# Latent attention: three absorbed products per head pair, with repeated rows moved by transfers

## The edit

Only the three unshifted products are made. The rows of the shifted weights, and those of the middle tile that each head needs, are the same numbers in other rows: ten transfers within SBUF per pair (`MOVES`) put them into a new buffer `wm`, and the scores read it. The zero-filled halves of `wkrT` go, and so do three of the five ScalarE copies of the turned weights. The output weights product goes from between the shared and the own scores of the first half to behind the own scores of the second half, from bank 5 to bank 7, and its two copies move with it. The loads of its weights, and then the moves, come behind the shift rows in SyncE's queue.

```diff
...
                                                  c.mla.wkv, c.mla.wo)
-        wrT, wkrT = sb("wrT", [P, 6, P]), sb("wkrT", [P, 2 * CTX])
-        wr = sb("wr", [P, 2, 2, 3, R])
+        wrT, wkrT = sb("wrT", [P, 3, P]), sb("wkrT", [P, CTX])
+        wr, wm = sb("wr", [P, 2, 3, R]), sb("wm", [P, 2, 4, R])
         mp = sb("mp", [P, 2, 2, DT, 2 * DCQ], F32R)
...
         xp_hi, xp_lo = c.counter("at_in3"), c.counter("at_in4")
-        zeroed, tern = c.counter("at_m5"), c.counter("at_m4")
+        zeroed, tern, wm_in = c.counter("at_m5"), c.counter("at_m4"), c.counter("at_m6")
         w_a, w_k, w_n, tab_in = c.mla.w_a, c.mla.w_k, c.mla.w_n, c.mla.tab_in
...
-        EV = 5
+        EV = 2
         TILE_ORDER = (1, 0, 2)
-        WR_SLOTS = ((0, 2), (1, 4), (5, 3))
+        MOVES = ((0, 0, 0, 96, 32), (0, 32, 1, 0, 64), (0, 96, 0, 0, 32),
+                 (1, 0, 1, 0, 64), (1, 64, 0, 32, 64), (2, 0, 2, 32, 64), (2, 64, 1, 64, 64),
+                 (3, 0, 2, 96, 32), (3, 32, 1, 64, 64), (3, 96, 2, 0, 32))
         QB_BANKS = (0, 1, 2, 3, 0, 1)
         S_BANKS = (2, 3, 0, 1)
-        TURN_BANK, NW_BANK = 5, 5
+        TURN_BANK, NW_BANK = 5, 7
         TERMS3 = ((0, 0), (0, 1), (1, 0))
...
                     sp.dma_start(kLt[0:CTX, :].bitcast(F32), kLL[0:CTX, :].bitcast(F32)).then_inc(k_copied.sem, 16)
+                def move_weights(p):
+                    sp.wait_ge(wr_done.sem, p + 1)
+                    for to, row, tile, first, count in MOVES:
+                        sp.dma_start(wm[row:row + count, p % 2, to, :], wr[first:first + count, p % 2, tile, :])\
+                            .then_inc(wm_in.sem, 16)
...
                     if p == 0:
+                        move_weights(0)
                         copy_keys()
                     copy_queries(p, 0)
+                    copy_queries(p, 1)
+                    sp.wait_ge(mt.sem, 2 * p + 1)
+                    send_shifts(sp, 0, 1)
                     if p + 1 < PAIRS:
...
                         c.mla.load_n(sp, p + 1)
-                    copy_queries(p, 1)
-                    sp.wait_ge(mt.sem, 2 * p + 1)
-                    send_shifts(sp, 0, 1)
+                        move_weights(p + 1)
...
                 def table(k):
...
-                pool.memset(wkrT[:, :], 0.0).then_inc(zeroed.sem, 1)
+                pool.memset(kLt[CTX:CTX + 2, :].bitcast(F32), 1.0).then_inc(zeroed.sem, 1)
                 pool.wait_ge(zeroed.sem, zeroed.at(1))
-                pool.memset(kLt[CTX:CTX + 2, :].bitcast(F32), 1.0).then_inc(zeroed.sem, 1)
-                pool.wait_ge(zeroed.sem, zeroed.at(2))
                 pool.wait_ge(ctx_in.sem, 64)
...
                 def absorbed_weights(p, bank):
                     dve.wait_ge(absorbed.sem, p + 1)
-                    dve.tensor_scalar(wr[:, p % 2, :, :, :].rearrange("p j t n -> p (j t n)"),
-                                      c.ps[:, bank, 0:6 * R], 1.0, None, ALU.mult).then_inc(wr_done.sem, 1)
+                    dve.tensor_scalar(wr[:, p % 2, :, :].rearrange("p t n -> p (t n)"),
+                                      c.ps[:, bank, 0:3 * R], 1.0, None, ALU.mult).then_inc(wr_done.sem, 1)
...
                     rotate(p, 4)
-                    weight_rest(p)
                     if p:
...
                     maximum(p, 7)
+                    weight_rest(p)
                     shifts(p, 1)
...
                 def turned_weights(p):
                     act.wait_ge(turned.sem, turned.at(p + 1))
-                    ps = c.ps[:, TURN_BANK, :]
-                    dst = wrT[:, :, :].rearrange("p t n -> p (t n)")
-                    act.activation(dst.rearrange("p (k n) -> p k n", n=DCQ)[:, 0:4:3, :],
-                                   ps[:, 0:2 * DCQ].rearrange("p (h n) -> p h n", h=2), ACT.Copy)\
+                    act.activation(wrT[:, :, :].rearrange("p t n -> p (t n)"), c.ps[:, TURN_BANK, 0:3 * P], ACT.Copy)\
                         .then_inc(turned_ev.sem, 1)
-                    act.activation(dst[:, DCQ:DCQ + 448].rearrange("p (h n) -> p h n", h=2)[:, :, 0:160],
-                                   ps[:, 32:352].rearrange("p (h n) -> p h n", h=2), ACT.Copy).then_inc(turned_ev.sem, 1)
-                    act.activation(dst[:, 352:416].rearrange("p (h n) -> p h n", h=2),
-                                   ps[:, 0:2 * DCQ].rearrange("p (k n) -> p k n", n=32)[:, 0:12:11, :], ACT.Copy)\
+                    act.activation(wkrT[:, :], c.ps[:, TURN_BANK, 3 * P:3 * P + CTX], ACT.Copy)\
                         .then_inc(turned_ev.sem, 1)
-                    for h in range(2):
-                        act.activation(wkrT[rows(h), h * CTX:(h + 1) * CTX], ps[rows(h), 3 * P:3 * P + CTX], ACT.Copy)\
-                            .then_inc(turned_ev.sem, 1)
...
                 fold_high(0)
-                act.wait_ge(zeroed.sem, zeroed.at(2))
                 turned_weights(0)
...
                         turned_weights(p + 1)
-                    weight_high(p)
                     query_high(p, 0)
...
                     shift_rows(p, 0)
+                    weight_high(p)
                     for k in range(4, 8):
...
                         pe.wait_ge(mp_lo.sem, p + 1)
-                    for j in range(2):
-                        for tile in range(3):
-                            h = (0, j, 1)[tile]
-                            mm = pe.matmul(c.ps[:, bank, (3 * j + tile) * R:(3 * j + tile + 1) * R],
-                                           wrT[:, WR_SLOTS[tile][j], :], wkrT[:, rows(h)],
-                                           start=True, stop=True)
+                    for tile in range(3):
+                        mm = pe.matmul(c.ps[:, bank, tile * R:(tile + 1) * R], wrT[:, tile, :], wkrT[:, :],
+                                       start=True, stop=True)
                     mm.then_inc(absorbed.sem, 1)
...
                 def scored_shared(p, half):
...
                     if half == 0:
-                        pe.wait_ge(wr_done.sem, p + 1)
+                        pe.wait_ge(wm_in.sem, wm_in.at(16 * len(MOVES) * (p + 1)))
                         if p:
                             pe.wait_ge(ex.sem, 4 * p - 1)
-                    else:
-                        pe.wait_ge(wn_lo.sem, wn_lo.at(p + 1))
+                    elif p + 1 < PAIRS:
+                        pe.wait_ge(turned_ev.sem, turned_ev.at(EV * (p + 2)))
                     for h in range(2):
-                        pe.matmul(c.ps[rows(h), 4 + half, :], wr[:, p % 2, h, 1, :], qcs[:, half, 1, h, :],
+                        pe.matmul(c.ps[rows(h), 4 + half, :], wm[:, p % 2, 1 + h, :], qcs[:, half, 1, h, :],
                                   start=True, stop=False, skip_group_check=True)
...
                 def scored_own(p, half):
...
                         for h, tile in ((0, 0), (1, 2)):
-                            mm = pe.matmul(c.ps[rows(h), 4 + half, :], wr[:, p % 2, cs, tile, :],
+                            w = wm[:, p % 2, 3 * h, :] if cs else wr[:, p % 2, tile, :]
+                            mm = pe.matmul(c.ps[rows(h), 4 + half, :], w,
                                            qcs[:, half, tile, cs, :], start=False, stop=(cs == 1),
...
                 def output_weight(p):
...
                     if p + 1 < PAIRS:
-                        pe.wait_ge(turned_ev.sem, turned_ev.at(EV * (p + 2)))
+                        pe.wait_ge(mp_lo.sem, p + 2)
                     else:
-                        pe.wait_ge(ex.sem, 4 * p - 1)
+                        pe.wait_ge(added.sem, 4 * p)
                     for h in range(2):
...
                         if p == 0:
-                            pe.wait_ge(zeroed.sem, zeroed.at(2))
+                            pe.wait_ge(zeroed.sem, zeroed.at(1))
                     if b == 1:
...
                     scored_shared(p, 0)
-                    output_weight(p)
                     scored_own(p, 0)
...
                     scored_own(p, 1)
+                    output_weight(p)
                     if p + 1 < PAIRS:
...
                      (dn, 16 * PAIRS), (ln_done, 2 * PAIRS), (ms, 6 * PAIRS), (wn_lo, PAIRS), (tern, 9 * PAIRS),
-                     (zeroed, 2)):
+                     (zeroed, 1), (wm_in, 16 * len(MOVES) * PAIRS)):
             s.done(n)
```

## The computation

```python
q_hk = (hidden_q @ Wq.T).reshape(Bv, Sv, H, K)
q_big = jnp.einsum('bshk,hkq->bshq', q_hk, w_kc_q)          # H 16, K 128, q 192
q_big = _apply_rope(q_big, sin_q[None, :, None, :], cos_q[None, :, None, :])
kv_r = _apply_rope(kv_c, sin_k[None], cos_k[None])          # 64 wide
q_r = jnp.einsum('bshq,hqr->bhsr', q_big, W_qr)
k_r = jnp.einsum('bld,hdr->bhlr', kv_r, W_kr)
scores = jnp.einsum('bhsr,bhlr->bhsl', q_r, k_r)
attn = jax.nn.softmax(scores, axis=-1)
ctx_c = jnp.einsum('bhsl,bld->bhsd', attn, kv_r)
ctx_lat = jnp.einsum('bhsd,hkd->bhsk', ctx_c, w_kc_kv)
ctx = ctx_lat.transpose(0, 2, 1, 3).reshape(Bv, Sv, H * K)
return ctx @ Wo.T
```

## Baseline

| | us |
|---|---|
| median of 3 runs (790.67 to 793.37) | 793.34 |
| the profiled execution, its own time | 789.98 |
| span of the profiled execution | 788.2 |
| PE busy in the span | 691.8 |
| DVE busy | 561.9 |
| ACT busy | 437.6 |
| one pair of the latent attention, repeating | 35.0 |

### Profiler output for the unedited kernel

How to read it: one execution, slowest core, us unless ns; L and a number is a source line. 1 busy time by engine, 2 the same in 40 slices (tenths; PEclk the granted TensorE clock), 3 DMA queues, 4 the chain that set the end, 5 groups by cost and what they waited for, 6 DMA issues and landing times. The chain is left out here.

```text
span 788.2 us, 13331 instructions
## 1 busy us (share of the span) xinstructions
PE 691.8 (88%) x4814; PEld 453.3 (58%) x4826; DVE 561.9 (71%) x1085; ACT 437.6 (56%) x920; POOL 197.1 (25%) x297
## 2 busy tenths in 40 slices
PE   5999989999999999999847369999858888879997
PEld 3555566666666766666533244666623444368886
DVE  5579678686867677686659973566568999475665
ACT  4558744645546363544639656455356999633222
POOL 2413001303031130303043613231022111352450
PEclk9999999999999999999988789999957999959999
DMA  4725433111203021110132205240020334403201
GB/s 123 194 59 165 147 88 71 52 35 48 78 3 82 20 62 31 52 44 2 27 91 54 82 8 147 69 109 3 2 58 4 71 83 107 120 2 109 77 32 53
DMA packets 50322, 52.53 MB, mean 67 GB/s; under 512 B 10150, under 2 KB 40934, under 8 KB 50150
## 3 DMA queue, kind: packets, MB, share of 16 engines
q1 hardware_dynamic: 49342, 51.22, 23.8%
q10 hardware_dynamic: 916, 0.47, 0.2%
HBM read 26.84 MB, written 2.04 MB: 37 GB/s over the span
## 5 line engine op out<-in xcount | busy, mean ns | idle before, releaser
L427 DVE TENSOR_REDUCE a_nm<-ps 128x2 f32<-128x512 f32 (+1 forms) x112 | 75.2, 688 | 28.0 <-PE ps L723 18.1
L2514 DVE TENSOR_REDUCE x_nm<-ps 128x2 f32<-128x512 f32 x128 | 80.0, 684 | 13.5 <-PE ps L2661 10.6
L1537 PE MATMUL ps<-m_xp,m_mp 128*128 128x512 f32 x288 | 75.4, 398 | 1.0 <-DVE m_wr L1227 1.0
L1408 ACT ACTIVATE m_junk<-ps,m_nm 128x256 bf16<-128x256 f32 x128 | 58.6, 484 | 22.6 <-DVE m_nm L1244 22.6
L2597 ACT ACTIVATE x_pt<-ps 128x1024 f32<-128x1024 f32 x64 | 63.9, 1023 | 7.4 <-PE ps L2692 7.1
L1191 POOL TENSOR_SCALAR fw<-fw,finv 128x256 f32<-128x256 f32 x24 | 11.6, 482 | 216.3 <-PE ps L1615 216.3
L2661 PE MATMUL ps<-kx,a_qs 48*128 48x256 bf16 x256 | 44.8, 297 | 19.1 <-DVE x_nm L2514 11.4
L1537 PEld LDWEIGHTS ps<-m_xp,m_mp 128*128 128x128 f32 x288 | 50.8, 188 | 14.7 <-issue 5.4
L3113 PE MATMUL ps<-x_xp,x_wp 128*128 128x512 f32 x216 | 54.8, 404 | 0.0
L1207 DVE TENSOR_TENSOR m_qcs<-ps,mw_tab 64x512 f32<-64x512 f32 x64 | 44.1, 688 | 7.3 <-PE ps L1537 4.2
L1214 DVE TENSOR_TENSOR m_qcs<-ps,mw_tab 128x512 f32<-128x512 f32 x64 | 41.2, 685 | 7.4 <-PE ps L1537 7.1
(11 more groups left out here) (305 smaller groups left out, 1675.4 us busy)
## 6 DMA issues: line engine op xcount, KB each, us to landing
a_qs<-a_parts SPq DMA_DIRECT2D x48, 128.0 KB
a_ks<-a_parts SPq DMA_DIRECT2D x48, 128.0 KB
m_q<-m_qs SPq DMA_DIRECT2D x32, 128.0 KB
x_gb<-scr_g SPq DMA_DIRECT2D x8, 512.0 KB, 3.6
fw<-in_f_w SPq DMA_DIRECT2D x12, 256.0 KB
a_qs<-a_ks SPq DMA_DIRECT2D x46, 64.0 KB
mw_wq<-in_m_wq SPq DMA_DIRECT2D x8, 256.0 KB, 3.0
mw_wo<-in_m_wo SPq DMA_DIRECT2D x8, 256.0 KB, 2.7
```

Of the source, the lines that this page charges most:

```text
L427: dve.tensor_reduce(dst, src, AX.X, ALU.max, negate=True).then_inc(mx_done.sem, 1)
L1408: act.activation(junk[:, n % 4, :], c.ps[:, S_BANKS[k % 4], qt * SEQ:(qt + 1) * SEQ], ACT.Exp, bias=nm[:, k // 4, one], accum_out=den[:, k ...
L1537: mm = pe.matmul(c.ps[:, QB_BANKS[k], :], mp[:, p % 2, w, dt, tile * P:(tile + 1) * P], xp[:, x, dt, half_cols(half)], start=((dt, w, x) = ...
L2514: dve.tensor_reduce(nm[:, n % ITEMS, QT * u:QT * u + QT], c.ps[:, score_bank(n, u), :].rearrange("p (t k) -> p t k", t=QT), AX.X, ALU.max, ...
```

## Forecast, written ahead of the run

The prediction took each of eight head pairs as gapless TensorE work up to the own-head scores, then a chain of latencies. Sum: 793.3 - 3.4 - 0.2 + 0.2 = 789.8 us, between 787.0 and 793.2.

## Measured

About level: a run takes 0.3% less time than it did.

| | before | after |
|---|---|---|
| median, 6 runs each, in turn on one chip, us | 792.68 | 788.58 |
| range of the runs, us | 790.67 to 793.85 | 788.12 to 791.22 |
| profiled execution, its own time / span, us | 789.98 / 788.2 | 788.12 / 786.3 |
| latent attention, first transfer of its own to first of the next stage, us | 295.49 | 292.49 |
| a middle pair, turning to turning, us | 34.98 | 34.55 |

The ratio of after to before is 0.997 (95% interval 0.9957 to 0.9983): the kernel is faster by 1.3 to 3.4 us. In the trace the changed stage is 3.00 us shorter. The medians differ by 4.1 us, which is more than the interval holds; the stage's own length in the trace is the steadier measure (the three kernels of this document with the product at its new place have 292.33, 292.42 and 292.49 us).

The account below looks back on a forecast made before the run.

Parts of the forecast that it names:

- a smaller copy: Latent attention, first pair only: the smaller VectorE copy gains some 0.2 us; elsewhere it sits in idle time.
- The main cause: Output weights product in TensorE's gapless part: taking it out brings the query parts and all behind 0.43 us forward per pair.
- The new place costs nothing: Behind the absorb records, before the transpose at 211.49: half the records (0.78 us) plus 0.43 us end before that.
- Eight pairs: Latent attention: the 0.43 us gain comes in each of eight head pairs, 3.4 us in all.
- The three products saved buy nothing: Absorb records: twelve (1.55 us) fill the time until VectorE's shifts are ready, so saving three products there gains nothing.
- The saved and the smaller copies: Five ScalarE copies becoming two, and the smaller VectorE copy, sit in idle time; only the first pair gains, some 0.2 us.
- The transfers: Ten issues at some 0.52 us each end at 220.1, before first use at 233.55; first pair may lose up to 1 us.
- The strongest way to end slower: Weight loads pushed to about 220 delay shift rows 1 us; third and fourth score products wait, seven times: about 797 us.

## Afterwards

### Why the prediction was right, and which of its steps were not

The forecast was 789.8 us from 793.3 (the median of the first three runs), 3.5 us less; its terms, 3.4 us for the moved product, 0.2 us for a smaller copy and 0.2 us lost to the transfers, add up to 789.9. Measured were 788.58 us from 792.68, a ratio of 0.997 (1.3 to 3.4 us less), and 3.00 us in the stage itself. The direction and the cause were right; the gain was put some 0.5 us too high, and that part was lost in the first pair.

**The main cause, right.** The forecast said that the output weights product costs 0.43 us per pair where it stood, in a stretch in which TensorE has no gap between the last products of one pair and the own-head scores of the next, and that everything behind hangs on those scores. The measured outcome has this cause: with that product moved (and its two copies and loads with it) and nothing else changed, a middle pair went from 34.98 to 34.56 us and the kernel to 0.9958 of the time before (788.31 us against 791.83); with it put back in the changed kernel, undisturbed pairs took 35.00 us again. The price was read from the start-to-start distance of two groups of matmuls, not from the 0.60 us that the group's row shows as busy; the measured 0.42 to 0.43 us confirms that reading. The two copies cannot be the cause: before the change their engines, ScalarE and VectorE, stood idle behind them for 1.33 and 1.07 us, waiting for TensorE. The rest of the change, three products fewer and ten transfers in their place, added nothing: the stage took 292.42 us with the product moved alone and 292.49 with everything.

**The new place costs nothing, right.** The product and six or even twelve records of the absorbed products fit ahead of the scores of the second half, which still wait for VectorE (0.31 us with twelve, 0.53 us with six).

**Eight pairs, partly wrong.** The term was 8 x 0.43 us. Seven pairs gave it (247.12 less 244.09 is 3.03 us). The first gave nothing net: the point in the second pair at which TensorE turns the next weights, which closes the first pair's part, came 48.40 us into the stage instead of 48.37. A further 0.2 us was expected there of the smaller VectorE copy. Both gains were there when measured apart: 0.31 us with the product moved alone, 0.33 us with the smaller copies and the product at its old place. The forecast left out the clock. With three products fewer at the start of the stage TensorE fell to half its clock for several us, and its first twelve packed matmuls took 4.91 us instead of 2.98. The price is 0.70 us: so much longer was the first pair with the product at its old place when the three products were made once, the clock falling, than when they were made twice, the clock at 1.00 (48.74 and 48.04 us). Adding the three, an estimate, gives 0.06 us more than before, close to the 0.03 measured. The work is not all that decides the fall: in one trace with the product moved and the three products made twice the clock fell too, some 3 us later, and why stays open.

**"The three products saved buy nothing", right here, wrong as a general step.** It was argued from waits alone. With the moved product in their place, making them twice changed a middle pair by 0.03 us. The saved and the smaller copies were worth nothing there either, as forecast (34.98 us with and without them). But without the moved product in the gap the saving is worse than nothing: the changed kernel with the product put back took 1.0029 of the time before, since the clock fell behind the longer gap in two of the middle pairs (0.38 and 0.50 us each) and at the start of the first; with the same products made twice, the ratio was 0.9993 and the clock stayed at 1.00. In the middle pairs the moved product thus also fills the gap that the saving leaves: with it TensorE waits 0.29 us there instead of 0.73, and the clock stayed at 1.00. The Trainium skill, page "TensorE: Matmul & The Clock Gate", section "The HAM clock gate", says that the slower clock is the default and activity releases it; these traces agree: at the start of the stage the clock went to level 0.50, 1.2 GHz, after 6 us of which TensorE was busy 4.33, and it was back at 1.00, 2.4 GHz, behind a stretch in which TensorE was busy all the time.

**The transfers, right in outcome, off in size.** Ten issues were put at 0.52 us each and took 0.66, so the last was issued 6.61 us after their start instead of 5.2; their reader comes 12.2 us later. In the first pair, where up to 1 us was feared and 0.2 us entered the sum without a row behind it, no cost shows: after the change TensorE reaches the first reader without a wait, and with the transfers, but the product in its old place and the absorbed products made twice, the same point came 48.04 us into the stage, against 48.37 before. The strongest way to end slower, the later weight loads holding up the shift rows, did not occur: the pairs stayed at 34.55 us, and with transfers but TensorE's old work they took 34.98 us as before.

### What to carry to other kernels

Before counting what an operation saves, find where its engine has no gap and where it waits for another: moving 0.43 us of unchanged work from the one place to the other was worth 3 us in seven pairs, and halving the work in the waiting place was worth nothing. Price such a move by the distance from the group's start to the next group's start. And when a change takes work from TensorE where it already waits, look at its granted clock behind that place: an emptier gap can cost time where the work itself cost none (1.0029 of the time before, here).

### What the runs showed of the hardware that was not expected

- A TensorE that is never idle for long can still lose its clock. With waits of 0.73 and 0.53 us in a row (busy 1.29 of 2.5 us), in a stage in which it is otherwise busy nearly all the time, the granted clock fell to 0.61 in the stretch behind, and 128x256 score matmuls took 0.41 instead of 0.28 us.
- It fell behind only two of the six such gaps of the same execution, and with waits of 0.29 and 0.53 us behind none. The same program thus has pairs of 35.00, 35.38 and 35.50 us.
- A transfer within SBUF of 32 or 64 rows of 256 bytes took SyncE 0.66 us to issue when ten came in a row (6.61 us), more than the 0.43 us of three of the four weight loads issued behind them (the first took 0.64), although each of those moves more.
